# New orders for the four engine queues of two runs of windowed attention, with a state space front placed among them

## The diff under test

Each of the four queues of `run_pe`, `run_dve`, `run_act` and `run_pool` issues the same operations in another order, in both runs. Besides, `keep_warm` loses its 5 matmul calls in the middle of each run, the end of run 0 has 4 calls in place of 8 and 3, and the load of the exponential table on ScalarE moves from the end of the first layer to behind `copy_hT` of the second. In the last layer of run 0 the state space front stands ahead of sequence 1's feed-forward operations. The buffers and the operations' own code stay. Unchanged lines are cut to the nearest one:

```diff
@@ -36,7 +36,7 @@
...
     "moe_start": 10, "moe_gate": 4, "moe_scaled": 5, "lin_start": 15, "lin_layer": 9,
-    "loc_begin": {8: 4, 12: 13, 13: 2, 16: 15, 17: 1}, "loc_normed1": 5, "tail_normed": 8, "tail_up": 3,
+    "loc_begin": {8: 4, 12: 13, 13: 2, 16: 15, 17: 1}, "tail_front": 4, "tail_normed": 8, "tail_up": 3,
     "tail_out": 1, "ssm_start": 12, "ssm_out": 5, 
...
@@ -2133,85 +2133,89 @@
...
             more = l + 1 < LAYERS * (r + 1)
-            scores(pe, l, 0, 0)
+            if l % LAYERS == 0:
+                scores(pe, l, 0, 0)
             transpose_rows(pe, l, 1)
+            if l % LAYERS > 0:
+                scores(pe, l, 0, 0)
             project(pe, l, 1, 0, KEYS)
...
             transpose_prob(pe, l, 0, 0)
+            project(pe, l, 1, 1, KEYS)
             transpose_prob(pe, l, 0, 1)
-            project(pe, l, 1, 1, KEYS)
+            project_v(pe, l, 1, 0)
+            project_v(pe, l, 1, 1)
+            weighted(pe, l, 0, 0)
             transpose_prob(pe, l, 0, 2)
-            project_v(pe, l, 1, 0)
-            weighted(pe, l, 0, 0)
-            project_v(pe, l, 1, 1)
             transpose_prob(pe, l, 0, 3)
+            weighted(pe, l, 0, 1)
             transpose_qk(pe, l, 1, 0, KEYS)
-            weighted(pe, l, 0, 1)
+            attention_out(pe, l, 0)
             transpose_qk(pe, l, 1, 1, KEYS)
             transpose_qk(pe, l, 1, 0, QUERIES)
-            attention_out(pe, l, 0)
             transpose_qk(pe, l, 1, 1, QUERIES)
...
             transpose_normed(pe, l, 0)
+            up(pe, l, 0, 0)
             transpose_prob(pe, l, 1, 0)
-            up(pe, l, 0, 0)
             up(pe, l, 0, 1)
+            transpose_prob(pe, l, 1, 1)
             up(pe, l, 0, 2)
-            transpose_prob(pe, l, 1, 1)
             transpose_prob(pe, l, 1, 2)
...
             weighted(pe, l, 1, 0)
+            if more:
+                transpose_rows(pe, l + 1, 0)
+            weighted(pe, l, 1, 1)
+            if more:
+                project(pe, l + 1, 0, 0, KEYS)
             if not more and follow:
                 follow.pe(pe, 3)
-            if more:
-                transpose_rows(pe, l + 1, 0)
-            weighted(pe, l, 1, 1)
-            if more:
-                project(pe, l + 1, 0, 0, KEYS)
+                follow.pe(pe, 4)
+            if more:
+                project(pe, l + 1, 0, 0, QUERIES)
+            attention_out(pe, l, 1)
+            if more:
+                project(pe, l + 1, 0, 1, KEYS)
             if not more and follow:
-                follow.pe(pe, 4)
-            attention_out(pe, l, 1)
-            if more:
-                project(pe, l + 1, 0, 0, QUERIES)
+                follow.pe(pe, 6)
             if not more:
...
             shift_rows(pe, l, 1)
+            if more:
+                project_v(pe, l + 1, 0, 1)
+                project(pe, l + 1, 0, 1, QUERIES)
             if not more and follow:
-                follow.pe(pe, 6)
-            if more:
-                project(pe, l + 1, 0, 1, QUERIES)
-                project(pe, l + 1, 0, 1, KEYS)
-            if not more:
+                keep_warm(k, pe, psum[:, 3, :], WARM["tail_front"])
+                follow.pe(pe, 9)
+            if more:
+                project_v(pe, l + 1, 0, 0)
+            if not more and not follow:
                 keep_warm(k, pe, psum[:, 3, :], WARM["tail_normed"])
             transpose_normed(pe, l, 1)
-            if more:
-                project_v(pe, l + 1, 0, 1)
-                keep_warm(k, pe, psum[:, 7, :], WARM["loc_normed1"])
-            if not more and follow:
-                follow.pe(pe, 9)
-            if more:
-                project_v(pe, l + 1, 0, 0)
-            if not more:
+            if not more and not follow:
                 keep_warm(k, pe, psum[:, 3, :], WARM["tail_up"])
             up(pe, l, 1, 0)
+            if more:
+                transpose_qk(pe, l + 1, 0, 0, KEYS)
             up(pe, l, 1, 1)
-            if more:
-                transpose_qk(pe, l + 1, 0, 0, KEYS)
+            up(pe, l, 1, 2)
+            if more:
                 transpose_qk(pe, l + 1, 0, 1, KEYS)
-            up(pe, l, 1, 2)
             if not more and follow:
                 follow.pe(pe, 10)
+            if more:
+                transpose_qk(pe, l + 1, 0, 0, QUERIES)
             down(pe, l, 1, 0)
...
             if more:
-                transpose_qk(pe, l + 1, 0, 0, QUERIES)
                 transpose_qk(pe, l + 1, 0, 1, QUERIES)
...
@@ -2224,31 +2228,31 @@
...
             divide(dve, l, 0, 0)
+            head_squares(dve, l, 1, 0, KEYS)
             row_tops(dve, l, 0, 2)
+            row_tops(dve, l, 0, 3)
             divide(dve, l, 0, 1)
-            row_tops(dve, l, 0, 3)
-            head_squares(dve, l, 1, 0, KEYS)
+            rotate(dve, l, 1, 0, QUERIES)
+            head_squares(dve, l, 1, 0, QUERIES)
+            rotate(dve, l, 1, 1, KEYS)
             divide(dve, l, 0, 2)
-            rotate(dve, l, 1, 0, QUERIES)
+            divide(dve, l, 0, 3)
+            head_squares(dve, l, 1, 1, KEYS)
+            head_squares(dve, l, 1, 1, QUERIES)
             unit_norm(dve, l, 1, 0, KEYS)
-            rotate(dve, l, 1, 1, KEYS)
-            head_squares(dve, l, 1, 0, QUERIES)
-            head_squares(dve, l, 1, 1, QUERIES)
-            head_squares(dve, l, 1, 1, KEYS)
-            divide(dve, l, 0, 3)
             rotate(dve, l, 1, 1, QUERIES)
+            unit_norm(dve, l, 1, 1, KEYS)
             unit_norm(dve, l, 1, 0, QUERIES)
-            unit_norm(dve, l, 1, 1, KEYS)
             unit_norm(dve, l, 1, 1, QUERIES)
...
             row_tops(dve, l, 1, 0)
+            row_tops(dve, l, 1, 1)
             ffn_normalize(dve, l, 0)
-            row_tops(dve, l, 1, 1)
             row_tops(dve, l, 1, 2)
+            ffn_affine(dve, l, 0)
             divide(dve, l, 1, 0)
             row_tops(dve, l, 1, 3)
-            ffn_affine(dve, l, 0)
             divide(dve, l, 1, 1)
...
@@ -2257,7 +2261,6 @@
...
                 add_ffn(dve, l, 0)
-                rotate(dve, l + 1, 0, 0, KEYS)
             if not more:
...
@@ -2265,30 +2268,36 @@
...
                 follow.dve(dve, 3)
+            if more:
+                rotate(dve, l + 1, 0, 0, KEYS)
+            if not more and follow:
                 follow.dve(dve, 5)
+            if more:
+                head_squares(dve, l + 1, 0, 0, QUERIES)
+                head_squares(dve, l + 1, 0, 0, KEYS)
+            if not more and follow:
                 follow.dve(dve, 6)
                 follow.dve(dve, 7)
+            add_attention(dve, l, 1)
+            if not more and follow:
                 follow.dve(dve, 8)
-            add_attention(dve, l, 1)
-            if more:
-                head_squares(dve, l + 1, 0, 0, KEYS)
+            if more:
+                rotate(dve, l + 1, 0, 0, QUERIES)
             ffn_statistics(dve, l, 1)
             if more:
-                head_squares(dve, l + 1, 0, 0, QUERIES)
+                rotate(dve, l + 1, 0, 1, KEYS)
             ffn_normalize(dve, l, 1)
             if more:
+                head_squares(dve, l + 1, 0, 1, KEYS)
+            ffn_affine(dve, l, 1)
+            if more:
+                unit_norm(dve, l + 1, 0, 0, KEYS)
                 head_squares(dve, l + 1, 0, 1, QUERIES)
-                rotate(dve, l + 1, 0, 1, KEYS)
-                unit_norm(dve, l + 1, 0, 0, KEYS)
-                rotate(dve, l + 1, 0, 0, QUERIES)
-            ffn_affine(dve, l, 1)
-            if more:
-                head_squares(dve, l + 1, 0, 1, KEYS)
+                rotate(dve, l + 1, 0, 1, QUERIES)
+                unit_norm(dve, l + 1, 0, 1, KEYS)
             if not more and follow:
...
             if more:
-                rotate(dve, l + 1, 0, 1, QUERIES)
-                unit_norm(dve, l + 1, 0, 1, KEYS)
                 unit_norm(dve, l + 1, 0, 0, QUERIES)
...
@@ -2309,72 +2318,72 @@
...
             copy_hT(act, l, 1)
+            if not more:
+                nc.scalar.preload_act_table_set(EXP_SET)
             exponential(act, l, 0, 0)
+            square_qk(act, l, 1, 0, KEYS)
             exponential(act, l, 0, 1)
-            square_qk(act, l, 1, 0, KEYS)
+            square_qk(act, l, 1, 0, QUERIES)
             exponential(act, l, 0, 2)
-            square_qk(act, l, 1, 0, QUERIES)
             copy_prob_T(act, l, 0, 0)
...
             copy_prob_T(act, l, 0, 1)
-            copy_prob_T(act, l, 0, 2)
             square_qk(act, l, 1, 1, QUERIES)
-            copy_v(act, l, 1, 0)
             square_qk(act, l, 1, 1, KEYS)
             copy_oT(act, l, 0, 0)
+            copy_prob_T(act, l, 0, 2)
+            copy_prob_T(act, l, 0, 3)
+            copy_v(act, l, 1, 0)
+            copy_oT(act, l, 0, 1)
+            copy_qkT(act, l, 1, 0, KEYS)
             copy_v(act, l, 1, 1)
-            copy_prob_T(act, l, 0, 3)
-            copy_qkT(act, l, 1, 0, KEYS)
-            copy_oT(act, l, 0, 1)
+            copy_qkT(act, l, 1, 1, KEYS)
```

(127 more changed lines are left out.)

## The computation

```python
x = x + 0.5 * moe(layernorm(x))          # 8 experts, top 1
x = x + linear_attention(layernorm(x))   # 6 layers
x = x + 0.5 * moe(layernorm(x))
x = x + 0.5 * local(layernorm(x))        # run 0 of local attention, 2 layers
x = x + state_space(layernorm(x))        # conv, scan over 256 steps, 16 states
x = x + 0.5 * local(layernorm(x))        # run 1 of local attention, 2 layers
# one layer of local:
qkv = shift_token(x) @ wqkv              # 128 -> 3 * 512, 8 heads of 64
q, k = l2norm(q) * qs, l2norm(k) * ks
q, k = rotary_xpos(q, k)                 # cos and sin terms, scaled by position
o = windowed_softmax_attention(q, k, v)  # window 64: own and previous block
x = x + o @ wo
h = layernorm(shift_token(x)) @ w1 + b1  # 128 -> 2 * 341
x = x + (a * gelu(g)) @ w2 + b2          # a, g: the halves of h
```

## The kernel as it stood

| | before |
|---|---|
| time, median of 3 runs | 474.69 us (473.81 to 474.79) |
| time of the profiled execution | 475.15 us |
| span of its slowest core (core 5) | 473.4 us |
| spans of the 8 cores | 468.2 to 473.4 us |
| TensorE matmuls busy | 380.3 us (80%) |
| VectorE busy | 328.0 us (69%) |
| ScalarE busy | 247.2 us (52%) |
| GpSimd busy | 188.8 us (40%) |
| chain that ended last, by engine | PE 28%, DVE 19%, POOL 10%, ACT 7%, issue 6% |

### Profiler output for the unedited kernel

The page is one execution under the profiler, slowest core; times in us unless marked ns, Lnnn a source line. Parts: engine busy times, 40 slices in busy tenths (PEclk is TensorE's granted clock), DMA queues, the critical chain, the costliest instruction groups (busy, mean ns, idle before and its releaser), DMA issues.

```text
span 473.4 us, 7907 instructions; the slowest of 8 cores (468.2 to 473.4 us)
## 1 busy us (share of the span) xinstructions
PE 380.3 (80%) x2802; PEld 290.9 (61%) x2802; DVE 328.0 (69%) x824; ACT 247.2 (52%) x728; POOL 188.8 (40%) x182
## 2 busy tenths in 40 slices
PE   4887888879799779686777777888878789686796
PEld 4666777746575556454666556676655567454685
DVE  2476767675666774858646589899987764858634
ACT  1242444342336665377563857765627665377551
POOL 1024333310442713718101265598863712718101
PEclk9998999999998999999999999899999989999989
DMA  8930000000000000000000000000000000000000
GB/s 228 345 138 0 2 1 1 2 1 0 1 0 2 1 1 1 0 2 1 2 1 0 0 3 0 2 0 1 1 0 1 3 1 0 2 1 0 2 12 11
DMA packets 1191, 9.15 MB, mean 19 GB/s; under 512 B 128, under 2 KB 384, under 8 KB 896
## 3 DMA queue, kind: packets, MB, share of 16 engines
q1 hardware_dynamic: 1152, 8.65, 5.8%
HBM read 8.39 MB, written 0.26 MB: 18 GB/s over the span
## 4 chain that ended last, share of the span: by engine, by line
PE 28%; DVE 19%; POOL 10%; ACT 7%; issue 6%; DVEq 0%; POOLq 0%; ACTq 0%
PE psum L1718 5%; POOL loc_inv_norm_sb L1967 5%; DVE loc_qk_sb L1829 3%; PE psum L1750 3%; PE psum L1214 2%; DVE loc_neg_top_sb L1839 2%; POOL loc_qk_sb L1955 2%; PE psum L1663 2%; ACT loc_prob_sb L1931 2%; PE psum L1781 2%; PE psum L1775 2%; PE psum L1682 2%; DVE loc_prob_sb L1848 2%; PE psum L1706 2%; PE psum L1740 2%
## 5 line engine op out<-in xcount | busy, mean ns | idle before, releaser
L1955 POOL TENSOR_TENSOR loc_qk_sb<-loc_qk_sb,loc_by_sin_sb 128x512 f32<-128x512 f32 x28 | 39.0, 1392 | 77.9 <-DVE loc_by_sin_sb L1808 77.9
L1931 ACT ACTIVATE loc_prob_sb<-psum,loc_neg_top_sb 128x128 f32<-128x128 f32 x128 | 45.3, 384 | 19.0 <-DVE loc_neg_top_sb L1839 18.7
L1452 POOL TENSOR_TENSOR ssm_read_sb<-wide_sb,ssm_c_row_sb 128x512 f32<-128x512 f32 x32 | 42.0, 1314 | 27.5 <-DVE wide_sb L1334 14.8
L1967 POOL TENSOR_TENSOR loc_inv_norm_sb<-loc_ss_sb,neg_half_sb 128x8 f32<-128x8 f32 x28 | 47.6, 1708 | 12.0 <-DVE loc_ss_sb L1820 11.5
L162 PE MATMUL psum<-pack_first_sb 128*128 128x128 f32 x310 | 43.6, 298 | 6.7 <-DMA pack_first_sb<-pack_first 6.7
L162 PEld LDWEIGHTS psum<-pack_first_sb 128*128 128x128 f32 x310 | 41.8, 214 | 8.7 <-DMA pack_first_sb<-pack_first 6.7
L1334 DVE TENSOR_TENSOR_SCAN wide_sb<-ssm_decay_sb,psum 128x512 f32<-128x512 f32 x28 | 33.9, 1213 | 4.7 <-PE psum L1178 4.4
L1663 PE MATMUL psum<-pack_loc_sb,loc_hT_sb 128*128 128x512 f32 x64 | 32.9, 624 | 3.5 <-ACT loc_hT_sb L1904 3.5
L1829 DVE SCALAR_TENSOR_TENSOR loc_qk_sb<-loc_inv_norm_sb,loc_qk_sb 128x512 f32<-128x512 f32 x32 | 28.3, 902 | 9.9 <-POOL loc_inv_norm_sb L1967 9.9
L1214 PE MATMUL psum<-ssm_read_sb,pack_first_sb 128*128 128x256 f32 x128 | 33.5, 389 | 2.1 <-POOL ssm_read_sb L1452 1.3
L1805 DVE TENSOR_TENSOR loc_qk_sb<-psum,rot_cos_sb 128x512 f32<-128x512 f32 x32 | 21.8, 682 | 13.6 <-PE psum L1663 13.6
(11 more groups left out here) (223 smaller groups left out, 939.3 us busy)
## 6 DMA issues: line engine op xcount, KB each, us to landing
pack_loc_sb<-pack_loc SPq DMA_DIRECT2D x1, 4232.0 KB, 28.1
pack_lin_sb<-pack_lin SPq DMA_DIRECT2D x1, 1926.0 KB, 14.0
pack_moe_sb<-pack_moe SPq DMA_DIRECT2D x1, 768.0 KB, 7.6
pack_ssm_sb<-pack_ssm SPq DMA_DIRECT2D x1, 679.0 KB, 29.3
pack_first_sb<-pack_first SPq DMA_DIRECT2D x1, 332.0 KB, 5.5
x_sb<-x SPq DMA_DIRECT2D x1, 256.0 KB, 3.6
out<-x_sb SPq DMA_DIRECT2D x2, 128.0 KB, 2.3
```

Of the source, the lines that this page charges most:

```text
L1452: nc.gpsimd.tensor_tensor(read[:, s], state[:, s], c_row[:, s:s + 1, :].broadcast_to([P, C, W]), ALU.mult).then_inc(read_ready, 1)
L1931: last = nc.scalar.activation(prob[:, a, cols], score_bank(a)[:, cols], ACT.Exp, bias=neg_top[:, a, g:g + 1], accum_out=total[:, a, g:g + 1])
L1955: nc.gpsimd.tensor_tensor(qk[:, j, half], qk[:, j, half], by_sin[:, j, half], ALU.add)\
L1967: nc.gpsimd.tensor_tensor(inv_norm[:, s, j, of(b)], ss[:, s, j, of(b)], k.neg_half[:, 0:HEADS], ALU.pow)\
```

## On the chip

Faster: a run takes 3.1% less time than it did.

The kernel after takes 459.92 us (median of 4 runs, 458.34 to 463.0), the kernel before 474.74 us beside it; the ratio is 0.9688 (0.9642 to 0.9735). The forecast was 468.4 us with a range of 463.0 to 474.0: the direction was right, the size less than half of what came.

What follows compares the result with a forecast made beforehand. Chains between the four in-order queues, tightest on GpSimd, were taken to bound the kernel. Gains of 4.8, 2.6 and 0.7 us sum to 8.1 (474.7 to 466.6); with 1.8 taken off, 468.4 us, range 463.0 to 474.0.

Steps and rivals of the forecast that it cites:

- the 1.8: Whole kernel: us taken off the summed gain of 8.1 us, for delayed second-layer scores and the other sequence's longer chain.
- GpSimd's unbroken stretch ends the first half, so what starts it earlier pays: First half of a layer: GpSimd works without a gap from 154.48 to 164.10 us, so what happens before sets that half.
- The queries' square on ScalarE, moved ahead, starts it earlier, 1.2 us per layer: First halves: square before the third exponential group brings rotation and GpSimd stretch 1.2 us earlier; 4.8 us over 4 layers.
- The last part of the chain: First half, after the inverse norms: last scaling, transposes and copies lead to sequence 1's scores at 167.16; no separate gain counted.
- Transposes ahead of the scores delay the second layer by 0.5 us: Second layer of each run: transposes ahead of sequence 0's scores delay them by about 0.5 us.
- The passages, 1.3 us each: Between layers: bias addition of 0.72 us goes last, gates ahead of a copy start it 0.6 us earlier; 2.6 us for two.
- The exit, 0.7 us: End of run 0: copies come before two gates, so the table load is no longer waited for the same way; 0.7 us.
- Fewer warming matmuls only shift slack: Fewer warming matmuls, and projections ahead of the output projection, shift slack only; no gain counted.
- the rival: Joins: delayed sequence 1 normalisation and second exponentials arrive last, fewer warming matmuls lower the clock; 477 us, slower chance 0.12.
- the other sequence's chain becomes the longer one: Whole kernel: part of the gain is lost to this chain; within the 1.8 us taken off, no size of its own.

## Review

### Why the forecast had the direction and missed the size

The main cause of the 14.8 us is that the first halves of the four layers became shorter. They are the stretch from the scores of sequence 0 to those of sequence 1, 24.69 us each before, 23.00 us in the first layer of each run and 21.86 us in the second after: 9.0 us together. With the first halves alone put back into the new kernel, they were 24.69 us again, the other stretches of the core compared kept their new lengths, and the kernel took 465.9 to 468.0 us. The exit into the state space block is second, 3.5 us at the same clock. The two passages between layers are third, 1.3 us each by length, of which the lower clock left 1.0 and 0.2 us between the medians of the cores.

The forecast gained 4.8 us in the first halves, 2.6 in the passages and 0.7 at the exit, and took 1.8 off. It counted the first halves and the exit far too small, and nothing in the runs bears out the 1.8.

This is how the first half moved as queue after queue got its new order (us behind the start of sequence 0's scores, at the full clock of 1.00, which is 2.4 GHz). GpSimd's stretch is its work from the sine sum of the first tile's queries to its last sine sum or inverse norm.

| queues in the new order | stretch begins | stretch ends | half ends |
|---|---|---|---|
| none | 12.0 | 21.6 | 24.69 |
| the queries' square alone (ScalarE) | 12.3 | 21.9 | 24.97 |
| the square and VectorE | 11.1 | 24.1 | 26.79 |
| VectorE and ScalarE | 10.9 | 21.7 | 26.14 |
| VectorE, ScalarE and TensorE | 10.9 | 21.7 | 24.37 |
| all four, first layers | 10.9 | 20.4 | 23.00 |
| all four, transposes ahead of the scores, second layers | 9.8 | 19.2 | 21.86 |

- **GpSimd's unbroken stretch ends the first half, so what starts it earlier pays: wrong as a rule.** With VectorE's and ScalarE's new orders it started 1.1 us earlier and yet ended when it did before, and the half was 1.45 us longer, since TensorE's old queue came later still. It was not quite unbroken before either (a gap of 0.27 us). Only with its own new order did it also end earlier, by 1.3 us; the other 0.4 us of the 1.69 lies behind it.
- **The queries' square on ScalarE, moved ahead, starts it earlier, 1.2 us per layer: wrong in the cause, and its nearness to 1.69 us is luck.** The start did come 1.1 us earlier, but the square alone did not move it and made the half 0.28 us longer (24.97 us). The square had stood behind the third exponential group, not the second. VectorE's queue held the rotation, which stood behind the third division: with VectorE's order the stretch began at 11.1 us. But VectorE's new order without the others' made the half 26.79 us and the kernel 2% slower. VectorE and ScalarE together gave 26.14, with TensorE 24.37, and all four 23.00. None of the kernels short of the last was faster than before; the gain belongs to the orders together. A forecast that prices one moved operation at a time cannot find it. GpSimd's order alone was not run.
- **The last part of the chain: left out.** GpSimd's new order took the gap out (0.27 us before, 0.58 with three new queues) and let the stretch end in a sine sum of 1.27 us where an inverse norm of 2.11 us stood. With GpSimd's order as before, the half was 1.37 us longer (24.37 against 23.00).
- **Transposes ahead of the scores delay the second layer by 0.5 us: wrong in sign.** They let ScalarE's two copies run under the scores, so that the projection of the keys follows the scores at once. Before, it waited 0.87 us for the copies after transposes of its own. With this piece undone both second layers grew by 1.15 us, from 21.86 to 23.01. Nor did the table load inside the second layer delay it: on core 4 it ends at 198.90, and the first exponential behind it waits for VectorE until 199.75. The two rows are core 0 before and core 4 after:

```profile
204.27 1.12 PE L1663 MATMUL psum<-pack_loc_sb,loc_hT_sb 128*128 128x512 f32 x2 [0.87 <-ACT loc_hT_sb L1904]
```

```profile
198.89 1.12 PE L1663 MATMUL psum<-pack_loc_sb,loc_hT_sb 128*128 128x512 f32 x2
```

- **The passages, 1.3 us each: right in length, partly by luck, and the clock took half of it.** With the passages alone put back they took 36.73 us at the full clock, against 35.42 and 35.32 at a clock of 0.95. The start of GpSimd's work did come 0.66 us earlier, where 0.6 was counted. But moving the bias addition of 0.72 us to the end brought little: a gap of 0.97 us opened in that work, which ended only 0.48 us earlier (31.59 to 31.11 us behind sequence 1's scores). The rest of the 1.3 us lies behind that end, which the forecast did not look at. And on 4 of 8 cores the second passage took 37.3 us at a clock of 0.86, longer than the 36.6 before. The gap is in this row of core 4 after:

```profile
187.75 3.31 POOL L1967 TENSOR_TENSOR loc_inv_norm_sb<-loc_ss_sb,neg_half_sb 128x8 f32<-128x8 f32 x2 [0.97 <-DVE loc_ss_sb L1820]
```

- **The exit, 0.7 us: the term most mis-sized, 3.5 us.** It was priced by the wait for one table load at its end. The whole chain in it became shorter. By the timelines (the exit before at a clock of 0.96, which is 0.5 us of its 37.99), from the start of sequence 1's scores: the feed-forward output of sequence 0 starts after 11.2 us and not 12.4, since the gates stand ahead of the copies. The inverse deviation of sequence 1 comes after 23.5 and not 25.9: its output projection starts 1.6 us earlier, and the attention sum no longer waits for all convolution steps. The first up projection comes after 26.4 and not 30.4, since the state space projections and the last three warming calls are no longer between; those calls alone were 0.75 us. How much of the 3.5 us is order and how much is fewer warming matmuls, no run separates.
- **Fewer warming matmuls only shift slack, or (the rival) bring a lower clock that decides: neither as it stood.** The passages after ran at 0.86 to 0.95 on every core, where the second of them kept 1.00 on 6 of 8 cores before; with the old passages and their 5 warming calls one core had 1.00 in both. But the exit after kept 1.00 on 6 of 8 cores, and on only 2 before, and the kernel was faster all the same. Whether the missing calls or the new order lowered the passages' clock was not separated.

The rest of the 1.8 us was taken off for "the other sequence's chain becomes the longer one". It had no row behind it. TensorE's old queue did become the longer chain when only VectorE and ScalarE were new (26.14 us), but not with all four.

### What to carry to other kernels

Where four in-order queues are reordered together, cut the trace at marks that both kernels have and compare lengths (a mark whose first record is missing in one trace stands late there); do not price the moves one by one, since a good order of one queue can be a loss with the old orders of the others (26.79 us against 24.69 here). Look for copies that stand between a matmul and the next one that needs them, and put the transposes that feed them ahead of independent matmuls. After a reordering read the granted clock of each stretch, even of those whose order is untouched.

### What the runs showed of the hardware

**The clock moves with what stands before.** The exit's new order took 33.98 us where its granted clock was 1.00 and 36.42 us where it was 0.91; all that had changed ahead was the place of two transposes and of the table load, which made the second layer 1.15 us longer. With three queues in the new order the untouched passage took 40.77 us at 0.83, and 36.61 us at 1.00 before, which cost more than all its first halves gained. Within that passage the clock is at one of two levels, 0.50 (1.2 GHz) or 1.00 (2.4 GHz):

```profile
172.27:175.18 2.91, 2.55 (x8) 1.95 (x9) 2.84 (x8) 2.89 (x15) 0.00 (x0) 0.50 0.00 0
...
178.09:181.00 2.91, 2.91 (x26) 2.76 (x24) 0.88 (x2) 2.12 (x4) 0.00 (x0) 1.00 0.00 0
```

What TensorE did just before such falls was not pinned down, and no run isolated it. The Trainium skill, page "TensorE: Matmul & The Clock Gate", section "HAM oscillation — how this bites in real kernels", has the array fall back to half the clock when its work comes in bursts with waits between. The two levels agree with these rows; that such waits caused the falls here, no run shows.

**VectorE and GpSimd hold each other up.** The scaling of queries and keys (line 1829) reads two operands from SBUF and takes 0.69 us, but up to 1.67 us in core 0's first half before. The summaries of the last scalings of that half, and of the same half after on core 4 (ns, minimum, median and maximum):

```profile
L1829 DVE SCALAR_TENSOR_TENSOR loc_qk_sb<-loc_inv_norm_sb,loc_qk_sb x3: 685/691/1671, 156.1 to 160.4; 128x512 f32<-128x512 f32 x3
```

```profile
L1829 DVE SCALAR_TENSOR_TENSOR loc_qk_sb<-loc_inv_norm_sb,loc_qk_sb x4: 679/688/693, 153.5 to 158.6; 128x512 f32<-128x512 f32 x4
```

The long one started at 157.09 us, while GpSimd was at its sine sum (156.94 to 158.22). The scaling ahead of it, which started at 156.13 in the midst of an inverse norm on 128x8, kept its 0.69 us. Over the kernel the 32 scalings fell from 28.3 to 24.2 us: an order can save busy time too. The Trainium skill, page "SBUF — State Buffer", section "Who interferes with whom", says that a VectorE instruction with two SBUF inputs contends with a GpSimd instruction that reads SBUF. The trace agrees for the sine sum: 1.67 us is 0.98 us more than 0.69. How much of the 9.0 us it makes was not isolated.
